# Layer 1's expert tiles: a ring of sixteen gathers, list scatters between causal masks, stores that catch up, final addition ahead of the shared one

## Chip, core and metric

The kernel runs on one core of one Trainium2 chip. The metric is the time of one execution in device microseconds (us). Of three runs the median was 1397.7 us (1397.43 to 1398.0).

## What is computed

Two transformer layers on 16 sequences of 256 tokens, 256 wide, in float32. Layer 0 is a Mamba mixer plus a mixture of eight experts plus a shared FFN. Layer 1, which the change concerns, is causal attention with 16 heads, plus eight experts of inner width 128 of which each token uses two, plus a shared FFN of inner width 256:

```python
xn = _layernorm(x, axis=-1)
x = x + _L1_attn_ref(xn, L1_attn_w_qkv, L1_attn_w_o) + _L1_ffn_ref(xn, ...)
...
scores = jax.nn.softmax(jnp.einsum('th,eh->te', xf, gate_w), axis=-1)
topk_w, topk_i = jax.lax.top_k(scores, K)
...
hgated = jax.nn.silu(g) * u
eo = jnp.einsum('eti,eih->eth', hgated, wd)
y = jnp.einsum('te,eth->th', cw, eo)
shared = jax.nn.silu(xf @ sg) * (xf @ su) @ sd
return (y + shared)
```

## The kernel before, in words

Every engine has an instruction stream written out by hand; semaphores tie them together. Nothing reorders them, so an instruction that waits holds up all that stands behind it on its engine. The names: PE is TensorE, ACT ScalarE, DVE VectorE, POOL GpSimd, SP SyncE.

**Attention of layer 1** runs in turns, and a turn works on several sequences at different stages. In TensorE's stream the front of a sequence's scores and the back of the one before interleave. Turns 17 and 18 are the last with causal masks: in turn 17 no new sequence is normalised, in turn 18 only the last sequence is left. POOL's part of a turn (`attention`, L882) is a list of eight steps; each applies one causal mask (`causal`, two AFFINE_SELECT instructions, L878), which waits for ScalarE's exponentials, and which TensorE's product with the values (`weigh`) waits for. Between the steps stand small DMAs.

**Routing.** Each token's number is written into its experts' lists in HBM by indirect DMAs of POOL, 128 tokens at a time: the scatters (`list_tokens`, L773 to L781; eight for every two sequences). The lists are read back by another indirect DMA (`fetch_lists`, L787), which waits until all scatters of its part have landed. There are two parts in layer 1: sequences 0 to 11 (part 1) and 12 to 15 (part 2). VectorE turns a fetched list into tile tables (`list_floats`, `list_done`), with a small transpose by TensorE between.

**Expert tiles.** 128 tokens of one expert make a tile: tiles 0 to 54 (NH = 55) belong to part 1, tiles 55 to 77 to part 2, 78 in all (N1). For every tile POOL sends two indirect DMAs: a gather of its rows into SBUF (`gather_tile`, L842) and a store of its results to their places in HBM (`store_tile`, L850). Twelve blocks of SBUF form the ring of the gathers (AHEAD1 = 12), so gather j waits until TensorE has transposed tile j - 12. Seven buffers hold results; a result is copied out of PSUM by ScalarE (`y_copy`, L1047), and store j waits for that copy. POOL's loop for the tiles sends gather j, then store j - 13 (BEHIND):

```python
        for j in range(EARLY_GATHERS, N1 + BEHIND[1]):
            ...
            if j < N1:
                gather_tile(1, j)
            if j >= BEHIND[1]:
                store_tile(1, j - BEHIND[1])
```

The first twelve gathers (EARLY_GATHERS) stand between the masks of turns 17 and 18. Behind the attention come the last twelve scatters, the fetch of part 2's list, and then the loop.

TensorE's tile phase has turns too (`last_turns`, L191). In turn t it multiplies tile t - 2 with its expert's gate and up weights, tile t - 4 with the down weights, and transposes tile t (L2142). VectorE copies the weights of the next tile's expert into place (L1492) and forms the gated product (L1504). One sequence's shared FFN follows in turns 2, 8, 14, ..., 74 (UPS), its down product a turn later, added to X by `add_down` (L1430). When part 1's stores have landed, SP loads the results of a sequence back (`load_y1`, L711), and VectorE adds them, weighted, to X (`finish`, L1855, four instructions): the final additions, eight of them in turns 63, 65, ..., 77 (FINALS), the others behind the last tile, where two shared FFNs are left as well. In turns 63, 69 and 75 there is a shared addition and a final one.

Of the kernel before, what the change touches and what calls it, by code (L numbers as in the profile page):

```python
# [18 lines left out]
P = 128  # L19
# [6 lines left out]
DOUBLED = (5, 8, 11, 12, 13)  # L26
LAG = 3
RING = 4
AHEAD1 = 12
EARLY_GATHERS = 12  # L30
YDEEP = 8

BLOCK = 32
# [17 lines left out]
UPS = {6 * n - 4: n for n in range(1, 14)}  # L51
FINALS = {NH + 8 + 2 * n: n for n in range(8)}
EARLY = len(UPS) + 1
BEHIND = 7, 13
MH, MP, MS, TAPS = 4, 64, 64, 4
PIECES = 3
I0, I1S, I1 = 512, 256, 128
# [164 lines left out]
def program(nc, ctx, a, out):  # L222
# [3 lines left out]
    def sem(name):  # L226
        return ctx.enter_context(nc.semaphore(name))
# [3 lines left out]
    def ev(name, credit=0, step=1, by=None, base=0):  # L231


        first = name not in named
        if first:
            named[name] = sem(name)
        e = Event(named[name], credit, step, base)
        if first and by:
            engines.setdefault(by, []).append(e)
        return e  # L240
# [41 lines left out]
    class Area:  # L282
# [5 lines left out]
        def take(self, *shape):  # L288
# [115 lines left out]
    CT = [SG[1][:, :], CT1]  # L404
    WM = HTt[0][:, :, :].rearrange("p i (a t) -> p (i a) t", t=P).rearrange("p (c h) t -> p c h t", h=MH)
    XG = ([XN[v % 2][:, v // 2, :] for v in range(RING)],
          [sh_dn[:, v, :] for v in range(I0 // P)] + [y[u][:, c, :] for y in (Y1, Y2) for u in range(2) for c in range(CH)])
    assert len(XG[1]) == AHEAD1
    XGT = [xT[u][:, :, 0:P] for u in range(2)]
    sh_flat = sh_gu[:, :, :].rearrange("p k n -> p (k n)")  # L410
# [55 lines left out]

    FF = [ffn_events(0, I0 // P, 0), ffn_events(1, I1S // P, NSEQ * I0 // P)]

    def expert_events(l):
        b = l * NJ  # L470
        x = {name: ev(f"expert_{name}", credit, 1, eng, b) for name, credit, eng in (
            ("xt", RING, "tensor"), ("xtc", 1, "scalar"), ("g", 2, "tensor"),
            ("sg", 1, "scalar"), ("h", 2, "vector"), ("dn", 2, "tensor"), ("yo", 2, "scalar"))}
        x["wg"] = ev("expert_wg", 0, 1, None, l * WHOLE)
        x["wu"], x["u"] = ev(f"expert_wu"), ev(f"expert_u", 1, 1, "tensor")
        x["got"] = [ev(f"expert_got{v}", 0, 16, None, (b + RING - 1 - v) // RING if v < RING else 0)
                    for v in range(RING if l == 0 else AHEAD1)]
        x["out"] = [ev(f"expert_out{v}", 0, 16, None, (b + RING - 1 - v) // RING if v < RING else 0) for v in range(YRING[l])]
        return x

# [5 lines left out]
    s_exp2, s_m21, s_placed, s_scratch = (sem(n) for n in ("exp2", "m21", "placed", "route_scratch_free"))  # L486
    s_slots = sem("slots")
    s_zero, s_list, s_turned, s_lidx = (sem(n) for n in ("zero_lists", "list_rows", "list_turned", "list_index"))
    s_scat = [sem(f"list_scatter{g}") for g in range(3)]
    s_table, s_run = sem("table_chain"), sem("run_start")  # L490

    def route_events(l):
# [242 lines left out]
    def _(eng):  # L735
# [37 lines left out]
        def list_tokens(l, m, part, parts):  # L773

            if part == 0:
                RT[l]["slot"].wait(eng, m)
            g = 0 if l == 0 else 2 if m * TB >= SPLIT * CH else 1
            for q in range(part * TB * TOPK // parts, (part + 1) * TB * TOPK // parts):
                k, t = q // TB, m * TB + q % TB
                eng.indirect_dma_start(lists[l], bass.IndirectOffsetOnAxis(slot_l[:, k, t:t + 1], 0),  # L780
                                       tok_i[:, k, t:t + 1], None).then_inc(s_scat[g], 16)  # L781

        def fetch_lists(g):
            n, rows = PARTS[g].tiles, lists[PARTS[g].l].rearrange("(b n) o -> b (n o)", n=P)
            eng.wait_ge(s_scat[g], 16 * PARTS[g].count * TOPK)
            eng.wait_ge(s_lidx, g + 1)
            eng.indirect_dma_start(list_i[0:n, :], None, rows, bass.IndirectOffsetOnAxis(tx_i[0:n, :], 0)).then_inc(s_list, 16)  # L787
            if g == 0:
                m = QUARTERS * MIXED
                eng.indirect_dma_start(list_i[BLOCK_ROW:BLOCK_ROW + m, :], None, rows,  # L790
                                       bass.IndirectOffsetOnAxis(bx_i[0:m, :], 0)).then_inc(s_list, 16)
# [45 lines left out]
        def gather_tile(l, j):  # L837

            x, ring = EX[l], len(EX[l]["got"])
            x["xt"].wait(eng, j, ring)  # L840
            col = list_column(j) if l == 0 else j
            x["got"][j % ring].mark(eng.indirect_dma_start(  # L842
                XG[l][j % ring], None, xn_rows[l], bass.IndirectOffsetOnAxis(slot_tok[:, col:col + 1], 0)))

        def store_tile(l, j):

            x, g = EX[l], 0 if l == 0 else 2 if j >= NH else 1
            x["yo"].wait(eng, j)
            col = list_column(j) if l == 0 else j
            x["out"][j % YRING[l]].mark(eng.indirect_dma_start(  # L850
                y_rows[g], bass.IndirectOffsetOnAxis(slot_row[:, col:col + 1], 0), yo(l, j), None))
# [30 lines left out]
        def attention(c, a, b, d):  # L882
            m, part = ((a.n - 3) // 2, (a.n - 3) % 2) if a and a.n > 2 else (None, 0)
            for step, (r, i, h) in enumerate(((d, 1, 1), (d, 2, 0), (d, 2, 1), (d, 3, 0), (d, 3, 1), (b, 0, 0), (b, 0, 1), (b, 1, 0))):
                if r:
                    causal(r, i, h)
                if step == 4 and c:
                    norm_stage(1, c)
                if m is not None and step < 3:
                    list_tokens(1, m, part * 3 + step, 6)  # L890
                if b and not a:
                    if step == 0:
                        eng.wait_ge(s_slots, 2)
                        for u in range(2):
                            N[1]["stored"][u].wait(eng, SPLIT // 2 - 1)
                        A["comb"].wait(eng, NSEQ - 1)
                    gather_tile(1, step)
                if d and not b and step < 4:
                    gather_tile(1, 8 + step)
            if a and a.n == SPLIT + 2:  # L900
                fetch_lists(1)
        static(NSEQ, 4, attention)

        list_tokens(1, NSEQ // 2 - 2, 1, 2)
        list_tokens(1, NSEQ // 2 - 1, 0, 1)
        fetch_lists(2)
        for j in range(EARLY_GATHERS, N1 + BEHIND[1]):
            if j == NH:
                eng.wait_ge(s_slots, 3)
                for u in range(2):  # L910
                    N[1]["stored"][u].wait(eng, NSEQ // 2 - 1)
            if j < N1:
                gather_tile(1, j)
            if j >= BEHIND[1]:
                store_tile(1, j - BEHIND[1])


    @block.scalar
# [251 lines left out]
    def _(eng):  # L1170
# [690 lines left out]
        for t, stages, up, down, last in last_turns():  # L1861
            tiles(*stages)
            if up:
                for i in range(FF[1]["ni"]):
                    gate_product(1, up, i)
            if down:
                add_down(1, down)
            if last:
                finish(last)
            if t == 5:  # L1870
                list_floats(2)
            if t == 7:
                list_done(2)
            if t == 10:
                table_tiles(2)
            if t == 16:
                table_weights(1)
# [613 lines left out]
```

## Time and profile before

| | |
|---|---|
| median of three runs | 1397.7 us |
| the profiled execution's own time | 1397.34 us |
| its span, first to last instruction | 1395.6 us |
| TensorE busy, share of the span | 94% |
| VectorE, ScalarE, GpSimd busy | 65%, 37%, 47% |
| mean granted TensorE clock | 0.986 |
| layer 1's tile phase (first transpose to last down product) | 1164.4 to 1373 us |

The profile shows one execution. Its page gives busy time by engine and a picture of the span in 40 slices; the trace behind it can be asked for the instructions of one engine in order of time, for who waited for whom, and for busy times in given stretches. In a timeline row stand start, duration, engine, source line, operation, what is written and read, the number of instructions merged into the row, and in brackets the engine's idle time before it and what ended that.

### The profile page before, as it was taken

To read this page: it belongs to the slowest core of one execution; us is meant where nothing else is said; L and a number is where in the kernel's file an instruction comes from. 1 tells how busy PE (TensorE), PEld (TensorE's weight loads), DVE (VectorE), ACT (ScalarE), POOL (GpSimd) and SP (SyncE) were. 2 spreads that over 40 slices of the span, in tenths; PEclk is the share of its full clock that TensorE was granted. 3 is DMA by queue.
4 is the path that set the end of the run, shared out by engine and by line. 5 is a ranking of instruction groups with operands and counts; after the bars stand their busy time and mean duration, and the time that the engine had idled before them with its cause. 6 is when DMAs were issued, how large, how long until landed. Compare 5 with 4: busy or idle time off the path is not lost.

```text
span 1395.6 us, 30111 instructions
## 1 busy us (share of the span) xinstructions
PE 1314.1 (94%) x10668; PEld 1038.9 (74%) x10684; DVE 910.6 (65%) x3115; ACT 510.8 (37%) x1096; POOL 653.8 (47%) x801
## 2 busy tenths in 40 slices
PE   7999999999999999899998889999998988999975
PEld 6888889888888888676666556666665657899974
DVE  4666535555555554599998788888888763333356
ACT  2222132222222222333433455655564544444431
POOL 2457333333333332455554144545544456777762
PEclk9999999999999999999999999999999999999998
DMA  9961941111111114600000201010110011332376
GB/s 340 215 59 33 86 108 50 47 46 47 47 50 50 47 46 156 190 1 0 0 0 0 68 25 48 25 47 25 47 38 18 10 39 28 102 104 99 103 259 223
DMA packets 77446, 102.05 MB, mean 73 GB/s; under 512 B 13021, under 2 KB 65260, under 8 KB 77312
## 3 DMA queue, kind: packets, MB, share of 16 engines
q1 hardware_dynamic: 59200, 62.35, 18.2%
q0 software_dynamic: 18112, 37.93, 8.4%
q8 instruction: 82, 1.34, 0.5%
q14 instruction: 52, 0.43, 0.1%
HBM read 64.26 MB, written 35.98 MB: 72 GB/s over the span
## 4 chain that ended last, share of the span: by engine, by line
PE 84%; DVE 11%; issue 3%; POOL 1%; DMA 0%; ACT 0%; SPq 0%; DVEq 0%; POOLq 0%
PE score L1898 49%; PE mixed L1898 18%; PE side L1898 10%; DVE score L1738 4%; PE side L2142 2%; PE side L1908 1%; DVE ARENA L1746 1%; PE mixed L2352 1%; POOL ARENA L815 1%; DVE WGU L1738 1%; DVE X L1855 1%; DMA sh_gu<-in_sh_gu 0%; DVE ARENA L1757 0%; PE side L2073 0%; DVE stats L1179 0%
## 5 line engine op out<-in xcount | busy, mean ns | idle before, releaser
L1738 DVE CUSTOM_DVE_ANT_0 score<-score,future_b 128x128 f32<-128x128 f32 (+1 forms) x512 | 167.3, 388 | 43.3 <-PE score L1898 42.7
L850 POOL DMA_INDIRECT y_rows<-sh_gu,slot_row x144 | 144.9, 1006 | 78.0 <-ACT sh_gu L1047 42.8
L878 POOL TENSOR_SCALAR_AFFINE_SELECT ARENA<-ARENA 128x256 f32<-128x256 f32 x256 | 102.7, 424 | 158.4 <-ACT ARENA L1087 158.2
L1898 PE MATMUL score<-xT,HT 128*128 128x128 f32 x912 | 167.2, 275 | 0.0
L842 POOL DMA_INDIRECT XN<-xn_rows,slot_tok x66 | 68.8, 1043 | 206.4 <-PE side L2142 191.4
L1087 ACT ACTIVATE ARENA<-score 128x768 f32<-128x768 f32 x128 | 103.9, 811 | 133.9 <-PE score L1898 133.6
L1898 PE MATMUL score<-ARENA 32*128 32x256 f32 (+1 forms) x2048 | 127.1, 354 | 24.3 <-DVE WGU L1738 12.6
L780 POOL DMA_INDIRECT lists<-token_no,w_in x128 | 125.3, 979 | 34.2 <-issue 31.1
L1898 PEld LDWEIGHTS score<-xT,HT 128*128 128x128 f32 x912 | 133.9, 192 | 0.0
L1047 ACT ACTIVATE sh_gu<-mixed 128x256 f32<-128x256 f32 x144 | 55.2, 383 | 207.8 <-PE mixed L1898 207.8
L815 POOL TENSOR_TENSOR ARENA<-tri_le,DT 128x1024 bf16<-128x1024 bf16 x48 | 90.2, 1894 | 87.6 <-PE mixed L1898 34.5
L1504 DVE TENSOR_TENSOR HT<-sh_gu,score 128x128 f32<-128x128 f32 (+1 forms) x135 | 61.5, 455 | 92.9 <-issue 45.4
L1041 ACT ACTIVATE sh_gu<-score 128x128 f32<-128x128 f32 (+1 forms) x144 | 61.1, 424 | 164.2 <-PE score L1898 164.2
L1898 PEld LDWEIGHTS score<-ARENA 32*128 32x128 f32 x2048 | 75.1, 189 | 59.3 <-issue 45.7
L1898 PE MATMUL score<-XT,sh_gu 128*128 128x256 f32 x512 | 115.8, 385 | 0.9 <-DMA sh_gu<-in_sh_gu 0.9
L1898 PEld LDWEIGHTS score<-XT,sh_gu 128*128 128x128 f32 x512 | 98.2, 194 | 14.6 <-DMA sh_gu<-in_sh_gu 1.3
L1898 PE MATMUL mixed<-ARENA,HT 128*128 x456 | 108.8, 382 | 0.0
L1479 DVE COPY xT<-WGU 128x256 f32 x114 | 35.8, 355 | 110.0 <-PE score L1898 109.6
L1898 PE MATMUL score<-xT,WGU 128*128 128x128 f32 x624 | 85.5, 281 | 13.0 <-issue 9.7
L1898 PEld LDWEIGHTS mixed<-ARENA,HT 128*128 128x128 f32 x456 | 82.4, 191 | 16.3 <-issue 7.5
L1425 DVE TENSOR_TENSOR HT<-SG,score 128x256 f32<-128x256 f32 x96 | 39.8, 418 | 81.4 <-ACT SG L947 76.1
L1898 PEld LDWEIGHTS score<-xT,WGU 128*128 128x128 f32 x624 | 80.0, 196 | 16.5 <-issue 11.0
(312 smaller groups left out, 2805.9 us busy)
## 6 DMA issues: line engine op xcount, KB each, us to landing
WGU<-in_gu SPq DMA_DIRECT2D x8, 1024.0 KB, 14.2
WGU<-y_rows SPq DMA_DIRECT2D x32, 256.0 KB, 3.1
ARENA<-y_rows SPq DMA_DIRECT2D x32, 256.0 KB, 3.7
xn_rows<-XN SPq DMA_DIRECT2D x24, 256.0 KB
X<-in_u SPq DMA_DIRECT2D x16, 256.0 KB, 13.0
ARENA<-in_dn SPq DMA_DIRECT2D x8, 512.0 KB
x_parked<-X SPq DMA_DIRECT2D x4, 1024.0 KB
X<-x_parked SPq DMA_DIRECT2D x4, 1024.0 KB
```

Source lines behind the costliest of these rows:

```text
L780: eng.indirect_dma_start(lists[l], bass.IndirectOffsetOnAxis(slot_l[:, k, t:t + 1], 0), tok_i[:, k, t:t + 1], None).then_inc(s_scat[g], 16)
L815: ins = eng.tensor_tensor(MHm[:, a, :, :, :].rearrange("p c h t -> p (c h) t"), tri_le[:, :].unsqueeze(1).broadcast_to([P, CH * MH, P]), a ...
L842: x["got"][j % ring].mark(eng.indirect_dma_start(XG[l][j % ring], None, xn_rows[l], bass.IndirectOffsetOnAxis(slot_tok[:, col:col + 1], 0)))
L850: x["out"][j % YRING[l]].mark(eng.indirect_dma_start(y_rows[g], bass.IndirectOffsetOnAxis(slot_row[:, col:col + 1], 0), yo(l, j), None))
L878: ins = eng.affine_select(out=m, in_=m, compare_op=ALU.is_ge, fill=0.0, base=0, pattern=[[0, 2], [1, P]], channel_multiplier=-1)
L1041: x["sg"].mark(act(se(l, r), bank[r.u][:, 0:w], ACT.Silu))
L1047: x["yo"].mark(act(yo(l, r.n), bank[6 + r.u][:, 0:D], ACT.Copy))
L1087: A["exp"][h].mark(act(PT[i % 2][:, 2 * h:2 * h + 2, :, :].rearrange("p r b q -> p r (b q)"), score[:, 2 * h:2 * h + 2, 0:HALVES * P], ACT ...
L1425: f["ht"].mark(tt(inner_rows(l, r, i), SG[i % 2][:, :], inner(l, r, i, late)[:, SEQ:2 * SEQ], ALU.mult))
L1504: x["h"].mark(tt(het(l, r), parts(se(l, r)), parts(up), ALU.mult))
L1738: ins = eng.tensor_tensor_reduce(s, s, future, -1.0, BIG, ALU.add, ALU.min, NM[:, c, j, at:at + 1])
L1898: return eng.matmul(o, l, r, start=start, stop=stop)
```

## The change

- The ring of layer 1's gathers grows from twelve to sixteen blocks; the four new ones are the buffers `XN`, which layer 1's normalisation used. For the semaphores of the last two blocks it takes those of the scatters of the earlier parts. Round 12 of POOL's loop, the first whose gather goes into the new blocks, waits until the normalised rows have been stored.
- In turn 17 twelve scatters go between the masks (two each in steps 0, 1, 4, 5, 6, 7), and gathers 0 and 1 in steps 2 and 3. Turn 18 sends gathers 2 to 5. The loop behind starts with gather 6, and the fetch of part 2's list stands behind gather 7.
- The stores follow 14 behind the gathers up to round 50; in rounds 51 to 57 two stores go per round, and from then on they are 7 behind.
- On VectorE `finish` stands ahead of `add_down`.

```diff
-AHEAD1 = 12
-EARLY_GATHERS = 12
+AHEAD1 = 16
...
-BEHIND = 7, 13
+BEHIND = 7, 14
+CATCH_UP = 50
...
-          [...] + [y[u][:, c, :] for y in (Y1, Y2) for u in range(2) for c in range(CH)])
+          [...] + [t[:, c, :] for t in (*Y1, *Y2, *XN) for c in range(CH)])
...
-                    for v in range(RING if l == 0 else AHEAD1)]
+                    for v in range(RING if l == 0 else AHEAD1 - 2)]
+        if l == 1:
+            x["got"] += [ev(f"list_scatter{g}", 0, 16, None, count * TOPK) for g, count in ((0, NT), (1, SPLIT * CH))]
...
                 if b and not a:
-                    if step == 0:
-                        eng.wait_ge(s_slots, 2)
-                        for u in range(2):
-                            N[1]["stored"][u].wait(eng, SPLIT // 2 - 1)
-                        A["comb"].wait(eng, NSEQ - 1)
-                    gather_tile(1, step)
+                    if step < 2:
+                        list_tokens(1, NSEQ // 2 - 2, 2 + step, 4)
+                    elif step < 4:
+                        if step == 2:
+                            eng.wait_ge(s_slots, 2)
+                            for u in range(2):
+                                N[1]["stored"][u].wait(eng, SPLIT // 2 - 1)
+                            A["comb"].wait(eng, NSEQ - 1)
+                        gather_tile(1, step - 2)
+                    else:
+                        list_tokens(1, NSEQ // 2 - 1, step - 4, 4)
                 if d and not b and step < 4:
-                    gather_tile(1, 8 + step)
+                    gather_tile(1, 2 + step)
...
-        list_tokens(1, NSEQ // 2 - 2, 1, 2)
-        list_tokens(1, NSEQ // 2 - 1, 0, 1)
-        fetch_lists(2)
-        for j in range(EARLY_GATHERS, N1 + BEHIND[1]):
+        stored = 0
+        for j in range(6, N1 + BEHIND[0]):
+            if j == AHEAD1 - 2 * CH:
+                for u in range(2):
+                    N[1]["stored"][u].wait(eng, NSEQ // 2 - 1)
             if j == NH:
                 eng.wait_ge(s_slots, 3)
-                for u in range(2):
-                    N[1]["stored"][u].wait(eng, NSEQ // 2 - 1)
             if j < N1:
                 gather_tile(1, j)
-            if j >= BEHIND[1]:
-                store_tile(1, j - BEHIND[1])
+            if j == 7:
+                fetch_lists(2)
+            lag = max(BEHIND[1] - max(j - CATCH_UP, 0), BEHIND[0])
+            for n in range(stored, j - lag + 1):
+                store_tile(1, n)
+                stored = n + 1
...
+            if last:
+                finish(last)
             if down:
                 add_down(1, down)
-            if last:
-                finish(last)
```

How it moves the instructions is seen at three places. First POOL behind the last attention turns, from the last gather between masks to the first stores (ARENA holds the masked exponentials, `lists` the lists in HBM, sh_dn, WGU and XN hold ring blocks, y_rows the results). Before:

```order
L878 AFFINE_SELECT ARENA<-ARENA 128x2x128 x2
L842 DMA WGU<-xn_rows,slot_tok 128x256
L878 AFFINE_SELECT ARENA<-ARENA 128x2x128 x2
L842 DMA WGU<-xn_rows,slot_tok 128x256
L878 AFFINE_SELECT ARENA<-ARENA 128x2x128 x2
L842 DMA WGU<-xn_rows,slot_tok 128x256
L878 AFFINE_SELECT ARENA<-ARENA 128x2x128 x2
L842 DMA WGU<-xn_rows,slot_tok 128x256
L878 AFFINE_SELECT ARENA<-ARENA 128x2x128 x2
L780 DMA lists<-token_no,w_in 32768x1 x12
L787 DMA w_in<-lists,table_index 23x128
L842 DMA sh_dn<-xn_rows,slot_tok 128x256 x2
```

The same stretch of POOL now begins with the gathers between masks:

```order
L881 AFFINE_SELECT ARENA<-ARENA 128x2x128 x2
L845 DMA sh_dn<-xn_rows,slot_tok 128x256
L881 AFFINE_SELECT ARENA<-ARENA 128x2x128 x2
L845 DMA sh_dn<-xn_rows,slot_tok 128x256
L881 AFFINE_SELECT ARENA<-ARENA 128x2x128 x2
L783 DMA lists<-token_no,w_in 32768x1 x2
L881 AFFINE_SELECT ARENA<-ARENA 128x2x128 x2
L783 DMA lists<-token_no,w_in 32768x1 x2
L881 AFFINE_SELECT ARENA<-ARENA 128x2x128 x2
L783 DMA lists<-token_no,w_in 32768x1 x2
L881 AFFINE_SELECT ARENA<-ARENA 128x2x128 x2
L783 DMA lists<-token_no,w_in 32768x1 x2
```

Before, the masks of turn 17 alternated with gathers and the twelve scatters stood in a block ahead of the list's fetch; now eight of the twelve are seen between masks (the other four stand in the two steps ahead of these rows); turn 18's masks, with a gather each, two more gathers and the fetch follow.

The second place is POOL's loop, in the rounds around 50 (gathers into sh_dn and WGU, stores from sh_gu into y_rows). Before:

```order
L842 DMA sh_dn<-xn_rows,slot_tok 128x256
L850 DMA y_rows<-sh_gu,slot_row 40960x256
L842 DMA sh_dn<-xn_rows,slot_tok 128x256
L850 DMA y_rows<-sh_gu,slot_row 40960x256
L842 DMA WGU<-xn_rows,slot_tok 128x256
L850 DMA y_rows<-sh_gu,slot_row 40960x256
L842 DMA WGU<-xn_rows,slot_tok 128x256
L850 DMA y_rows<-sh_gu,slot_row 40960x256
L842 DMA WGU<-xn_rows,slot_tok 128x256
L850 DMA y_rows<-sh_gu,slot_row 40960x256
```

And now:

```order
L845 DMA sh_dn<-xn_rows,slot_tok 128x256
L853 DMA y_rows<-sh_gu,slot_row 40960x256
L845 DMA sh_dn<-xn_rows,slot_tok 128x256
L853 DMA y_rows<-sh_gu,slot_row 40960x256 x2
L845 DMA WGU<-xn_rows,slot_tok 128x256
L853 DMA y_rows<-sh_gu,slot_row 40960x256 x2
L845 DMA WGU<-xn_rows,slot_tok 128x256
L853 DMA y_rows<-sh_gu,slot_row 40960x256 x2
L845 DMA WGU<-xn_rows,slot_tok 128x256
L853 DMA y_rows<-sh_gu,slot_row 40960x256 x2
L845 DMA WGU<-xn_rows,slot_tok 128x256
L853 DMA y_rows<-sh_gu,slot_row 40960x256 x2
```

Gather and store alternated through the whole loop; now seven rounds have two stores for one gather.

The third place is VectorE in turn 63 (score is PSUM, ARENA holds the loaded results). Before:

```order
L1504 TENSOR_TENSOR HT<-sh_gu,score 128x128
L1430 TENSOR_TENSOR X<-X,score 128x512
L1855 SCALAR_TENSOR_TENSOR X<-ARENA,cw,X 128x256 x4
L573 TENSOR_LOAD tile_expert
L1492 ISA
L1492 COPY WGU<-WGU 128x512
L1504 TENSOR_TENSOR HT<-sh_gu,score 128x128
```

And now:

```order
L1516 TENSOR_TENSOR HT<-sh_gu,score 128x128
L1867 SCALAR_TENSOR_TENSOR X<-ARENA,cw,X 128x256 x4
L1442 TENSOR_TENSOR X<-X,score 128x512
L576 TENSOR_LOAD tile_expert
L1504 ISA
L1504 COPY WGU<-WGU 128x512
L1516 TENSOR_TENSOR HT<-sh_gu,score 128x128
```

The four instructions of the final addition have gone ahead of the shared addition; the weight copy of the next turn stands behind both in either order.

## Rows read from the trace of the kernel before

**Rows 1.** Windows: stretch, length, busy us of PE, PEld, DVE, ACT, POOL; clock; DMA.

```profile
1215.95:1322.00 106.05, 106.05 (x701) 97.01 (x700) 39.58 (x110) 46.34 (x145) 81.04 (x83) 1.00 0.30 102
...
1331.20:1339.50 8.30, 8.27 (x48) 7.71 (x49) 5.04 (x15) 3.21 (x11) 6.47 (x7) 0.75 0.86 283
1339.50:1372.90 33.40, 29.00 (x182) 25.37 (x181) 19.43 (x53) 12.29 (x38) 17.84 (x19) 1.00 0.65 209
```

**Rows 2.** Timeline of POOL: last scatter, list fetch, store 54, gather 77.

```profile
1168.72 0.96 POOL L780 DMA_INDIRECT lists<-token_no,w_in  x1 [0.30 <-issue]
1177.43 1.19 POOL L787 DMA_INDIRECT w_in<-lists,table_index  x1 [7.75 <-DMA lists<-token_no,w_in]
...
1321.80 1.01 POOL L850 DMA_INDIRECT y_rows<-sh_gu,slot_row  x1 [0.30 <-issue]
...
1346.76 0.97 POOL L842 DMA_INDIRECT WGU<-xn_rows,slot_tok  x1 [0.30 <-issue]
```

**Rows 3.** Timeline of PE: last mask's product, then tile turns 5 to 8.

```profile
1155.35 0.86 PE L1898 MATMUL mixed<-ARENA,WGU 128*32 128x256 f32 x16
...
1175.20 1.06 PE L1898 MATMUL score<-xT,WGU 128*128 128x128 f32 x8
...
1176.75 1.06 PE L1898 MATMUL score<-xT,WGU 128*128 128x128 f32 x8
...
1180.97 1.28 PE L1898 MATMUL score<-xT,WGU 128*128 128x128 f32 x8 [2.52 <-issue]
...
1186.06 3.62 PE L1898 MATMUL score<-XT,WGU 128*128 128x256 f32 x16
```

**Rows 4.** Timeline of DVE: the cast behind the list of part 2.

```profile
1180.32 0.22 DVE L1395 CAST w_in<-w_in 23x128 f32<-23x128 int32 x1 [3.44 <-DMA w_in<-lists,table_index]
```

**Rows 5.** Timeline of PE: transposes of tile 62, then turns 64 to 73.

```profile
1316.92 0.38 PE L2142 MATMUL side<-ident,sh_dn 128*128 128x128 f32 x2
...
1323.86 1.05 PE L1898 MATMUL score<-xT,WGU 128*128 128x128 f32 x8
...
1331.23 2.04 PE L1898 MATMUL score<-xT,WGU 128*128 128x128 f32 x8 [5.66 <-issue]
...
1339.50 3.62 PE L1898 MATMUL score<-XT,WGU 128*128 128x256 f32 x16
...
1349.34 1.13 PE L1898 MATMUL score<-xT,WGU 128*128 128x128 f32 x8 [1.41 <-ACT xT L1035]
...
1353.25 1.13 PE L1898 MATMUL score<-xT,WGU 128*128 128x128 f32 x8 [0.58 <-ACT xT L1035]
```

**Rows 6.** Timeline of ACT: results of tile 0 and tile 54 copied out.

```profile
1175.18 0.38 ACT L1047 ACTIVATE sh_gu<-mixed 128x256 f32<-128x256 f32 x1 [0.16 <-PE mixed L1898]
...
1310.93 0.39 ACT L1047 ACTIVATE sh_gu<-mixed 128x256 f32<-128x256 f32 x1 [0.16 <-PE mixed L1898]
```

**Rows 7.** Timeline of DVE: first final addition; a shared addition six turns later.

```profile
1329.00 1.79 DVE L1855 SCALAR_TENSOR_TENSOR X<-ARENA,cw,X 128x256 f32<-128x256 f32 x4 [4.25 <-DMA ARENA<-y_rows]
...
1346.43 0.69 DVE L1430 TENSOR_TENSOR X<-X,score 128x512 f32<-128x512 f32 x1 [1.79 <-PE score L1898]
```

**Rows 8.** Waits of POOL, 1120.2 to 1134 and 1135.7 to 1154.5: total, times, longest.

```profile
POOL ARENA L878 <- ACT ARENA L1087: 7.7, 4, 3.3
...
POOL ARENA L878 <- ACT ARENA L1087: 3.9, 6, 1.3
```

**Rows 9.** Timeline of POOL: the last causal mask.

```profile
1153.73 0.76 POOL L878 TENSOR_SCALAR_AFFINE_SELECT ARENA<-ARENA 128x256 f32<-128x256 f32 x2
```

**Rows 10.** Gathers: time to landing over the phase; median from 1336 to 1349.

```profile
DMA to landing us min/median/max: 2.7/2.8/4.4
...
WGU<-xn_rows,slot_tok POOLq DMA_INDIRECT x2, 3.8
```

**Rows 11.** The page's costliest groups: count, busy us, mean ns, idle before.

```profile
L1738 DVE CUSTOM_DVE_ANT_0 score<-score,future_b 128x128 f32<-128x128 f32 (+1 forms) x512 | 167.3, 388 | 43.3 <-PE score L1898 42.7
...
L780 POOL DMA_INDIRECT lists<-token_no,w_in x128 | 125.3, 979 | 34.2 <-issue 31.1
```

More of the change, by code:

```diff
@@ L406, in program @@
     XG = ([XN[v % 2][:, v // 2, :] for v in range(RING)],
-          [sh_dn[:, v, :] for v in range(I0 // P)] + [y[u][:, c, :] for y in (Y1, Y2) for u in range(2) for c in range(CH)])
+          [sh_dn[:, v, :] for v in range(I0 // P)] + [t[:, c, :] for t in (*Y1, *Y2, *XN) for c in range(CH)])
     assert len(XG[1]) == AHEAD1
@@ L467, in program @@
     FF = [ffn_events(0, I0 // P, 0), ffn_events(1, I1S // P, NSEQ * I0 // P)]
+    s_scat = [ev(f"list_scatter{g}").sem for g in range(3)]
     def expert_events(l):
@@ L488, in program @@
     s_zero, s_list, s_turned, s_lidx = (sem(n) for n in ("zero_lists", "list_rows", "list_turned", "list_index"))
-    s_scat = [sem(f"list_scatter{g}") for g in range(3)]
     s_table, s_run = sem("table_chain"), sem("run_start")
@@ L902, in _ @@
         static(NSEQ, 4, attention)
-        list_tokens(1, NSEQ // 2 - 2, 1, 2)
-        list_tokens(1, NSEQ // 2 - 1, 0, 1)
-        fetch_lists(2)
-        for j in range(EARLY_GATHERS, N1 + BEHIND[1]):
+        stored = 0
[3 more added lines that the diff above has]
+                    N[1]["stored"][u].wait(eng, NSEQ // 2 - 1)
             if j == NH:
                 eng.wait_ge(s_slots, 3)
-                for u in range(2):
-                    N[1]["stored"][u].wait(eng, NSEQ // 2 - 1)
             if j < N1:
                 gather_tile(1, j)
-            if j >= BEHIND[1]:
-                store_tile(1, j - BEHIND[1])
+            if j == 7:
[4 more added lines that the diff above has]
+                stored = n + 1
+        assert stored == N1
     @block.scalar
```

## The prediction

> **What bounds the kernel now.** I read the stretches by windows first, then POOL's timeline over the last 250 us, then TensorE's and DVE's timelines at each place where TensorE was not busy.
>
> In the middle of layer 1's tile phase TensorE is busy 106.05 of 106.05 us, so nothing can be won there; POOL is busy 81.04 us of it in 83 DMAs [rows 1]. But that is not POOL's whole load: from the list fetch at 1177.43 to gather 77 at 1346.76 lie 131 indirect DMAs, one every 1.29 us, with hardly a wait between [rows 2]. A tile needs two of them, 2.59 us. TensorE goes from the shared FFN of turn 8 (1186.06) to that of turn 62, which follows tile 62's transposes (1316.92), in 131 us for 54 turns, 2.42 us each [rows 3, 5]. So POOL is slightly slower than TensorE, and what POOL starts late stays late. Three waits of TensorE follow from it or from the order on DVE:
>
> 1. After the attention POOL sends twelve scatters (the last at 1168.72), waits 7.75 us until they have landed, and only then fetches the list of the second part [rows 2]. DVE stands in its stream until that list is there (3.44 us, at 1180.32) [rows 4], and TensorE idles 2.52 us at turn 7 [rows 3].
> 2. Store 54, the last of the first part, leaves at 1321.80 [rows 2], although ScalarE copied tile 54's result out at 1310.93 to 1311.32 [rows 6]. The loads behind it feed the first final addition, for which DVE waits 4.25 us and begins at 1329.00 [rows 7]. DVE's weight copies stand behind it, and TensorE idles 5.66 us and then works at half speed for a while: its first eight matmuls take 2.04 us instead of 1.13, and the granted clock of the stretch is 0.75 [rows 1, 5].
> 3. Where a turn has both a shared addition and a final one (turns 63, 69, 75), DVE waits 1.79 us for TensorE's shared product [rows 7], adds, then makes the final addition (four instructions, about 1.8 us), and the next weight copy comes late: TensorE waits 1.41 us at 1349.34, and the same again one cycle of six turns later [rows 5].
>
> **The change, term by term.** Time is counted against the profiled execution: 1397.34 us, span 1395.6; the median of the runs is 0.36 us higher. "Turn" and "tile" are as in the text above.
>
> *Scatters into the attention's turn 17.* The twelve scatters go between the causal masks, ten early gathers out or later. After the masks POOL has 151 DMAs left instead of 157. The fetch then comes at about 1160 with its scatters long landed, and wait 1 goes. Plain turns are 1.55 us apart (1175.20, 1176.75) [rows 3]; so turn 7 would start at 1178.30, turn 8, with the list's transpose ahead of it (0.2), at 1180.05, and the FFN at 1181.6. It started at 1186.06. Gain **4.4 us**; bounds 2.5 (the idle time alone) and 4.5.
>
> What it costs: turn 17 has six DMAs more, 7.7 us of POOL. The first two scatters fall into waits for ScalarE that were there anyway: 7.7 us in four waits [rows 8]. The last four cost 5.2 us against 3.9 us in six waits [rows 8], so the masks from there on come up to 1.3 us later. The last mask started at 1153.73 and takes 0.76 [rows 9]; it would end at 1155.8, and the product that needs it started at 1155.35 [rows 3]. With a little for the signal I take **0.7 us** lost; bounds 0 (TensorE's own chain hides it) and 7.7 (nothing hides it, rival B). The gathers that move from turn 17 to later are not missed: the first tile uses gathers 0 to 5, all sent by the end of the masks.
>
> *Ring of sixteen, stores 14 behind, catching up.* After the masks POOL can send gathers 6 to 15 at once and then waits for tile 0's result, copied at 1175.18 to 1175.56 [rows 6], 1176.3 with the 0.7. From there it runs without a stop: store 36 (72 DMAs on) at 1269.3, then seven turns with two stores each, so that store 54 comes 29 DMAs later: 1306.7. The tile's result is there at 1311.3 less 3.7 (4.4 won, 0.7 lost), 1307.6. So store 54 leaves at about 1307.7, where the old order would, shifted by 3.7, give 1318.1. From store 54 to the first addition's start are 7.2 us now (1321.80 to 1329.00) [rows 2, 7]: the data are there at 1314.9. DVE, with the final addition now ahead of the shared one, wants them at 1324.75 (where its wait began) less 2.4 for the shared addition with its wait, less 3.7: 1318.6. They are 3.7 us early, so wait 2 goes. Without it the FFN of turn 68 would start five pitches after turn 64's start, 1323.86 + 7.75 = 1331.6, not 1339.50 [rows 5]: 7.9 us. A final addition in a plain turn still costs what it costs at 1353.25, 0.58 idle and some restart, 0.75 [rows 5]; this now shows at turn 67 too. Gain **7.2 us**; bounds 5.7 and 7.9.
>
> *The swap of the two additions.* In turns 69 and 75 the final addition fits into the 1.79 us wait. Gain 1.4 each, **2.8 us**; bounds 0 and 3.1. Turn 63's share is in the term before.
>
> *What the catch-up costs.* With stores 7 behind, POOL waits for results, and gather 62 leaves only behind store 54, at 1309.0. It needs 0.97 to be issued and 2.8 to land, or 3.8 once the loads and stores of the final additions run beside it [rows 2, 10]: 1312.8 to 1313.8. Tile 62's transposes start at 1316.92 less 3.7, 1313.2 [rows 5]. POOL's pair then loses 0.17 us a tile on TensorE until a shared FFN gives it back, so the tight places are the last tile before each FFN, tiles 62, 68 and 74. Between 0 and 1 us each; I take **1.3 us** in all. Bounds 0 and 4.8 (landing at the longest seen, 4.4).
>
> Behind turn 75 nothing changes: the last stores wait for results as before, and DVE and the two late FFNs are as long as they were.
>
> Sum: 1397.34 - 4.4 - 7.2 - 2.8 + 0.7 + 1.3 = 1384.9; 1385.3 on the median's scale. I say **1385.0**.
>
> *A rule that speaks against the scatters.* Among all 128 scatters, of which 116 are sent in stretches where DVE is at work, POOL takes 979 ns for one; with DVE nearly idle, at 1168.72, 0.96 us [rows 2, 11]. So the price of a scatter does not depend on DVE here, and that price stands in the sum. The Trainium skill, page SBUF — State Buffer, section "SBUF: two separate sides", warns that DVE's two-port operations lock POOL out of writing descriptors, with an example of some 620 ns alone against 3100 ns beside a copy. By that example, an estimate, twelve scatters would cost 30 us more, and the kernel would need 1415.
>
> **The rivals.**
> A, the catch-up does not catch up: store 54 leaves as late against TensorE as now, because POOL's DMAs take longer or wait for results. For it: POOL reaches store 54 less than 1 us ahead of the result. Against: 3.7 us of reserve behind it. It gives back up to 7.2 us: 1388.5 to 1392.
> B, the masks pay in full: TensorE waits for the masks of turns 17 and 18, up to 7.7 us where I took 0.7: 1386.5 to 1392. Against: the waits of rows 8.
> A and B together leave under 2.8 us of gain, no change.
> C, scatters are held beside DVE: each of the twelve waits for one DVE instruction of the commonest kind there, 388 ns [rows 11]; 4.7 us, so 1389.6. Against: the 979 ns. This is the skill's rule at the price that rows allow.
> D, the slower side: in turns 51 to 81 gathers come short in turn after turn, TensorE pauses in each, and its granted clock falls to 0.75 as in the stretch behind the long stall, that is, for a part of the time to 1.2 instead of 2.4 GHz. Those turns lasted 75 us; at 0.75 they last 25 us more: 1385 + 25 = 1410. It decides when a gather lands over 1 us late in several turns running. Against: from 1339.50 to 1372.90 TensorE also paused every few turns, was busy 29.00 of 33.40 us, and the clock stayed at 1.00 [rows 1].
>
> **How the numbers follow.** My forecast, all three waits gone: 0.70, between 1381 and 1388.5 by the bounds of the terms. A 0.12, B 0.08, C 0.03, A with B 0.03, D 0.04. The range from 1381 to 1392 takes in A, B and C and leaves out D and the joint case, and some of the forecast's own error. A measurement of this kernel can tell about 0.2%, 2.8 us, from no change: faster by more is 0.93, within it 0.03, slower 0.04.
>
> **What would show it.** In the profile after: the list fetch near 1160 without a wait for scatters; no DVE wait for the list; no TensorE idle at turn 7; store 54 within 1 us of its result's copy; the first final addition without a wait for its loads; shared additions without a wait for TensorE in turns 63, 69 and 75; gather-bound waits of TensorE below 2 us in sum. I am wrong if turns 17 and 18 grow by over 2 us, if DVE waits for loads at turn 63 again, or if TensorE waits for gathers at many turns behind turn 60.

## The result, and the profile after

The change takes **1385.0 us**, median of four runs (1383.26 to 1387.43), against 1397.6 us for the kernel before (four runs, 1396.87 to 1398.0): a ratio of 0.992 [0.9905, 0.9935]. The interval of the ratio lies clear of 1. The profiled execution of the change took 1387.43 us, with a span of 1385.7 and a mean clock of 0.988.

The two profiled spans differ by 9.9 us only, because this execution comes to attention turn 17, the first place that the change touches, 4.18 us later than that of before. What is compared below are therefore stretches from turn 17 on, between landmarks in TensorE's timeline: the router's counting products in turn 17 (1122.92 before, 1127.10 after), the last product of the attention with the values (1155.35, 1158.85), the transposes of tiles 8, 62, 64, 68, 70, 74 and 76, the first of the two shared FFNs behind the last tile ("late FFN"), and the end.

First POOL's timeline of the change: a scatter between masks, the list fetch, stores 0 and 54.

```profile
1126.64 0.96 POOL L783 DMA_INDIRECT lists<-token_no,w_in  x1 [0.30 <-issue]
...
1161.37 1.17 POOL L790 DMA_INDIRECT w_in<-lists,table_index  x1 [0.31 <-issue]
...
1179.24 0.99 POOL L853 DMA_INDIRECT y_rows<-sh_gu,slot_row  x1 [7.79 <-ACT sh_gu L1059]
...
1310.76 0.96 POOL L853 DMA_INDIRECT y_rows<-sh_gu,slot_row  x1 [0.44 <-ACT sh_gu L1059]
```

The fetch no longer waits for scatters [rows 2]; POOL's wait now lies where it harms nobody, ahead of tile 0's result. Store 54 waits for ScalarE's copy of its own tile: POOL has caught up completely. TensorE's timeline of the change at the last mask, at the tile turns 5 and 7, and from turn 66 to the transposes of tile 68:

```profile
1158.85 0.86 PE L1910 MATMUL mixed<-ARENA,WGU 128*32 128x256 f32 x16 [0.20 <-POOL ARENA L881]
...
1178.60 1.06 PE L1910 MATMUL score<-xT,WGU 128*128 128x128 f32 x8
...
1181.69 1.06 PE L1910 MATMUL score<-xT,WGU 128*128 128x128 f32 x8
...
1326.14 1.06 PE L1910 MATMUL score<-xT,WGU 128*128 128x128 f32 x8
...
1328.43 1.13 PE L1910 MATMUL score<-xT,WGU 128*128 128x128 f32 x8 [0.58 <-ACT xT L1047]
...
1332.26 0.44 PE L2154 MATMUL side<-ident,WGU 128*128 128x128 f32 x2 [0.55 <-DMA WGU<-xn_rows,slot_tok]
```

The idle 2.52 us at turn 7 [rows 3] and the 5.66 us at turn 65 [rows 5] are gone. What is left are small waits: 0.58 us at turn 67, where DVE's weight copy stands behind a final addition (the row names ScalarE; DVE's copy ran from 1327.91 to 1328.33, and r10 below, without that final addition, has no wait there), 0.55 for gather 68 and, six turns later, 0.80 for gather 74. DVE's timeline of the change shows why the long waits went: the list's cast and the first final addition no longer wait for data [rows 4, 7], and the shared addition behind it no longer waits for TensorE.

```profile
1180.21 0.21 DVE L1407 CAST w_in<-w_in 23x128 f32<-23x128 int32 x1
...
1321.37 1.79 DVE L1867 SCALAR_TENSOR_TENSOR X<-ARENA,cw,X 128x256 f32<-128x256 f32 x4
1323.23 0.69 DVE L1442 TENSOR_TENSOR X<-X,score 128x512 f32<-128x512 f32 x1
```

The stretches in us, for all profiles of this study (a column is the time between two landmarks; "tile 8 to 62" was 131.1 to 131.2 everywhere, and 62 to 64 was 8.3 except for scatters-back, 8.8):

| kernel | turn 17 to last product | to tile 8 | 64 to 68 | 70 to 74 | 76 to late FFN | 62 to late FFN | late FFN to end | turn 17 to end |
|---|---|---|---|---|---|---|---|---|
| before | 32.43 | 30.49 | 14.09 | 8.65 | 8.43 | 55.98 | 22.70 | 272.68 |
| change | 31.75 | 26.08 | 7.90 | 7.99 | 6.82 | 47.63 | 21.98 | 258.60 |
| r0 change again | 31.75 | 26.07 | 7.68 | 7.45 | 6.83 | 46.83 | 22.89 | 258.70 |
| r8 change, third | 33.15 | 26.07 | 7.73 | 7.51 | 6.82 | 47.00 | 22.24 | 259.61 |
| r1 no swap | 31.76 | 26.08 | 8.72 | 8.61 | 8.43 | 50.57 | 22.24 | 261.81 |
| r2 no catch-up | 31.76 | 26.08 | 12.42 | 7.33 | 6.82 | 51.39 | 22.40 | 262.78 |
| r3 ring of 12 | 31.75 | 26.08 | 7.48 | 7.47 | 6.82 | 46.69 | 21.93 | 257.61 |
| r6 scatters back | 31.09 | 32.69 | 8.49 | 7.18 | 6.83 | 47.88 | 21.97 | 264.72 |
| r4 swap alone | 33.30 | 32.60 | 14.71 | 7.10 | 6.91 | 53.54 | 21.98 | 272.60 |
| r5 scatters alone | 31.81 | 26.07 | 12.04 | 8.78 | 8.44 | 54.07 | 21.93 | 265.06 |
| r7 gathers ahead | 31.75 | 26.08 | 7.05 | 7.08 | 6.82 | 45.77 | 21.91 | 256.67 |
| r9 gathers ahead again | 33.13 | 26.07 | 7.16 | 7.17 | 6.82 | 45.96 | 23.17 | 259.49 |
| r10 finals moved | 33.14 | 26.07 | 6.20 | 6.18 | 6.83 | 44.02 | 21.90 | 256.29 |
| r11 finals moved, ring 12 | 34.81 | 26.07 | 6.20 | 6.18 | 6.82 | 44.01 | 22.05 | 258.10 |

From turn 17 to the end the change saves 272.68 - 258.60 = 14.08 us: 0.7 in the masks' turns, 4.4 up to tile 8, 8.35 from tile 62 to the late FFN, 0.7 behind it (tiles 8 to 62 took 0.1 longer).

### The profile page after: what moved, and what is told of

Same layout as the page of the kernel before. It is cut to its first block, busy times and chain, and to the rows that moved or that the text cites. A ratio compares the mean times of both kernels' runs of the same rounds, so it can differ in the third digit from the quotient of the medians.

```text
span 1385.7 us, 30127 instructions
## 1 busy us (share of the span) xinstructions
PE 1315.5 (95%) x10684; PEld 1036.9 (75%) x10684; DVE 911.9 (66%) x3115; ACT 510.8 (37%) x1096; POOL 654.4 (47%) x801
## 4 chain that ended last, share of the span: by engine, by line
PE 79%; DVE 10%; issue 5%; POOL 4%; DMA 1%; ACT 0%; SPq 0%; DVEq 0%; POOLq 0%
PE score L1910 46%; PE mixed L1910 17%; PE side L1910 10%; DVE score L1750 4%; PE side L2154 2%; PE side L1920 1%; PE mixed L2364 1%; POOL lists L783 1%; DVE ARENA L1758 1%; DVE WGU L1750 1%; POOL ARENA L818 1%; DVE X L1867 1%; POOL WGU L845 1%; POOL ARENA L881 0%; DVE ARENA L1769 0%
## 5 line engine op out<-in xcount | busy, mean ns | idle before, releaser
L845 POOL DMA_INDIRECT XN<-xn_rows,slot_tok x84 | 86.5, 1030 | 211.2 <-PE side L2154 191.9
L959 ACT ACTIVATE SG<-score 128x256 f32<-128x256 f32 x96 | 36.7, 383 | 145.3 <-PE score L1910 139.4
L1910 PE MATMUL score<-xT 128*128 128x128 f32 x456 | 88.3, 275 | 1.0 <-ACT xT L1047 1.0
```

Source lines behind the costliest of these rows:

```text
L845: x["got"][j % ring].mark(eng.indirect_dma_start(XG[l][j % ring], None, xn_rows[l], bass.IndirectOffsetOnAxis(slot_tok[:, col:col + 1], 0)))
L1910: return eng.matmul(o, l, r, start=start, stop=stop)
```

## The experiments

The chips of these runs were less steady than that of the result: the kernel before took 1403.69 us there in the median (1398.22 to 1416.73) beside r0 to r3, 1401.14 (1395.29 to 1410.37) beside r4 to r7, and 1405.0 (1399.24 to 1410.74) beside r8 to r11. Ratios are to these, and differences of 1 to 3 us between two kernels are not resolved by them. The table's stretches resolve more: the eleven profiles with the scatters between the masks agree within 0.01 us up to tile 8, and the three of the change within 0.6 us where gathers come late. The first column varies with the granted clock (see the end of the document), and the last but one with the last output DMA, which ends 2.5 to 3.7 us after the last addition.

**r0, the change again.** 

> The changed kernel itself, for the spread on one chip. All theories: 1385 us, within 1383.5 to 1387; the two waits of TensorE for gathers, at tiles 68 and 74, come again with 0.3 to 1 us each, and turn 63 has no wait for loads.

1394.28 us (1388.34 to 1397.06), ratio 0.9914 [0.9879, 0.9948], which agrees with the result's 0.992; the time itself is above the expected range, as the kernel before is slower beside it too. Gather 68 came 0.32 us late; ahead of tile 74 the trace names no wait for a gather. Turn 63 has no wait for loads, as expected.

**r1, no swap.** On VectorE the shared addition is ahead of the final one again:

```diff
-            if last:
-                finish(last)
             if down:
                 add_down(1, down)
+            if last:
+                finish(last)
```

> The shared addition ahead of the final one again, all else as changed. Theory (the final addition fills the wait for the shared product): in turns 63, 69 and 75 VectorE waits 1.8 us again and TensorE about 1.4 us at turns 65, 71, 77; 4.4 us in sum, less some 1 us of the waits for gathers, which a later TensorE does not need: 3 to 4.5 us above the changed kernel, 1388 to 1389.5. Rival (the early stores alone free turn 63 and the order does not matter): as the changed kernel, 1385.

1394.61 us, ratio 0.9935 [0.9906, 0.9964]. The waits are back at turns 65, 71 and 77. TensorE's timeline of r1:

```profile
1329.17 1.13 PE L1910 MATMUL score<-xT,WGU 128*128 128x128 f32 x8 [1.33 <-ACT xT L1047]
...
1346.20 1.13 PE L1910 MATMUL score<-xT,WGU 128*128 128x128 f32 x8 [1.37 <-ACT xT L1047]
```

At 1363.09 it is 1.37 us again. The releaser named is ScalarE's copy, but that ended at 1328.32, 0.85 us before TensorE went on at 1329.17. What came last is DVE's weight copy (1328.65 to 1329.07): the shared addition stands first again, waits 1.79 us for TensorE's product until 1326.34, and the final addition and the copy follow it. From tile 62 to the late FFN r1 takes 50.57, the change 46.83 to 47.63: the swap is worth 2.9 to 3.7 us, and the rival, that the order does not matter, is out. In r1 no gather is late: TensorE wants them later.

**r2, no catch-up.** The stores stay 14 behind:

```diff
-        for j in range(6, N1 + BEHIND[0]):
+        for j in range(6, N1 + BEHIND[1]):
...
-            lag = max(BEHIND[1] - max(j - CATCH_UP, 0), BEHIND[0])
+            lag = BEHIND[1]
```

> Stores 14 behind to the end, all else as changed. Theory (store 54 must leave early for the first final addition): store 54 leaves some 8 us later, the first final addition waits about 4.5 us for its loads, TensorE idles about 4 us at turn 65 and restarts slowly, while the waits for gathers at tiles 68 and 74 vanish: 3 to 6 us above the changed kernel, 1388 to 1391. Rival (the earlier start of POOL is enough): 1385, or 1383.5 without the waits for gathers.

1395.69 us, ratio 0.9921 [0.9892, 0.9949]. VectorE's and then TensorE's timeline of r2 show the old stall:

```profile
1330.78 1.79 DVE L1867 SCALAR_TENSOR_TENSOR X<-ARENA,cw,X 128x256 f32<-128x256 f32 x4 [4.41 <-DMA ARENA<-y_rows]
```

```profile
1333.75 2.05 PE L1910 MATMUL score<-xT,WGU 128*128 128x128 f32 x8 [4.09 <-issue]
```

Eight matmuls take 2.05 us instead of 1.06: the granted clock is 0.50 from 1333.70 to 1336.60, the lower of TensorE's two levels, as behind the stall of before [rows 1, 5]. The stretch 64 to 68 is 12.42 us, 4.5 to 4.7 more than with the catch-up; from tile 62 on it is 3.8 to 4.6, as gather 74 is not late here. The rival, that POOL's earlier start is enough, is out.

**r3, ring of twelve.** AHEAD1 = 12 and no blocks of XN, with all else as in the change:

```diff
-AHEAD1 = 16
+AHEAD1 = 12
...
-          [...] + [t[:, c, :] for t in (*Y1, *Y2, *XN) for c in range(CH)])
+          [...] + [t[:, c, :] for t in (*Y1, *Y2) for c in range(CH)])
```

> A ring of twelve blocks instead of sixteen, all else as changed. Theory (POOL waits for tile 0's result before store 0 in any case, and later a gather's block has long been free when its turn in POOL's stream comes): no difference, 1384 to 1386. Rival (the four more gathers at the start are what lets POOL reach store 54 in time): POOL's loop starts four DMAs, 5 us, later, turn 63 waits again: 1386.5 to 1390.

1393.26 us (1385.15 to 1395.53), ratio 0.9892 [0.9847, 0.9937]. No stretch is longer than in the profile of the change. POOL's timeline of r3, gather 12 and store 0:

```profile
1178.06 1.15 POOL L843 DMA_INDIRECT sh_dn<-xn_rows,slot_tok  x1 [1.47 <-PE side L2152]
...
1188.23 0.99 POOL L851 DMA_INDIRECT y_rows<-sh_gu,slot_row  x1 [6.53 <-ACT sh_gu L1057]
```

POOL does wait 1.47 us for a block, but the wait for tile 0's result behind it is shorter in return, 6.53 us instead of 7.79, and store 54 leaves 5.33 us ahead of tile 62's transposes in both kernels. **The four new blocks bring nothing here**; the catch-up works with twelve.

**r4, the swap alone**, in the kernel before (the diff of r1 the other way round).

> The kernel before with the final addition ahead of the shared one, nothing else. Theory: turns 71 and 77 lose their waits, 1.5 us each; at turn 63 the loads are as late as before and the shared addition now comes behind the wait, 0.6 us worse: 1395 to 1396. Rival (order does not matter while stores are late): 1397.5.

1398.52 us, ratio 0.9969 [0.9948, 0.999]. 70 to 74 fell by 1.55 us and 76 to the late FFN by 1.52; 64 to 68 grew by 0.62, as expected, as there the loads hold the final addition anyway (TensorE idles 6.29 us). So without the catch-up the swap has two places to act, with it three. From turn 17 on this profile is hardly shorter than that of before all the same (272.60 against 272.68): its masks' turns took 0.9 us longer, and the stretch to tile 8 took 2.1 us longer, as POOL waited 8.74 us for its scatters.

**r5, the scatters alone**: the kernel before with the scatters between the masks as in the change, the list fetch behind gather 7, stores 13 behind, ring of twelve, no swap. **r6, the scatters back**: the change, with the gathers between the masks and the twelve scatters behind them:

```diff
-                    if step < 2:
-                        list_tokens(1, NSEQ // 2 - 2, 2 + step, 4)
...
-                    else:
-                        list_tokens(1, NSEQ // 2 - 1, step - 4, 4)
+                    gather_tile(1, step)
...
+        list_tokens(1, NSEQ // 2 - 2, 1, 2)
+        list_tokens(1, NSEQ // 2 - 1, 0, 1)
+        fetch_lists(2)
-        for j in range(6, N1 + BEHIND[0]):
+        for j in range(12, N1 + BEHIND[0]):
```

> The kernel before with the twelve scatters between the masks and the list's fetch behind gather 7; ring of twelve, stores 13 behind, old order of additions. Theory: the wait for the list at turn 7 goes (4.4 us), masks cost 0.5 to 0.7, and POOL, which starts store 0 some 6 us earlier, reaches store 54 about 2.4 us earlier against TensorE, which shortens the wait at turn 63 to about 2 us: 1390 to 1392. Rival (the list's wait is hidden or comes back as another): 1396 to 1398.

> The scatters in a block behind the masks again, twelve gathers between the masks, all else as changed. Theory: the wait for the list at turn 7 comes back, 4.4 less 0.5 for the masks; POOL reaches store 54 some 2 us later against TensorE, still in time for turn 63; waits for gathers grow by 1 to 2 us: 1389 to 1391. Rival (the ring of sixteen and the catch-up bring all of it): 1385.

r5: 1395.53 us, ratio 0.9956 [0.9932, 0.9979]; the stretch to tile 8 is 26.07, as in the change. DVE's wait for the loads at turn 63 falls from 4.25 to 2.48 us; store 54 leaves 1.27 us earlier against tile 62's transposes, not the 2.4 us expected. r6: 1394.2 us, ratio 0.9953 [0.9923, 0.9983]; the stretch is 32.69. POOL's and TensorE's timelines of r6:

```profile
1180.21 1.19 POOL L790 DMA_INDIRECT w_in<-lists,table_index  x1 [9.63 <-DMA lists<-token_no,w_in]
```

```profile
1184.28 2.05 PE L1906 MATMUL score<-xT,WGU 128*128 128x128 f32 x8 [4.92 <-issue]
```

The scatters took 9.63 us to land here, not 7.75 [rows 2], TensorE idled 4.92 us and then ran eight matmuls at half speed. So the scatters between the masks are worth 30.49 - 26.08 = 4.4 us against the profile of before, and 6.5 and 6.6 against r4 and r6; what they remove varies from run to run. What they cost: the masks' turns take 31.75 us in the change, 31.09 in r6, whose clock falls at the same place: 0.66.

**r7 and r9, gathers ahead.** Once the first part's stores are out, three gathers more than in the change go ahead of the stores:

```diff
-        for j in range(6, N1 + BEHIND[0]):
+        for j in range(6, N1 + BEHIND[0] + 3):
...
-            lag = max(BEHIND[1] - max(j - CATCH_UP, 0), BEHIND[0])
+            lag = max(BEHIND[1] - max(j - CATCH_UP, 0), BEHIND[0]) + min(max(j - NH - BEHIND[0] + 1, 0), 3)
```

> As changed up to store 54; then three gathers go without a store, so that stores follow 10 behind. Theory (with 7 behind, the last gather ahead of each shared FFN comes short): TensorE's waits for gathers at tiles 68 and 74 vanish, 1.3 to 2 us below the changed kernel: 1382.5 to 1384. Rival (the waits only move to the final additions, or stores of the last tiles come late): 1385 or more.

> The change once more, as the yardstick on the same chip for the three runs beside it. From the router's counting products of turn 17 to the end it took 258.6 and 258.7 us in two profiles: 258.6 again, with the stretches 64 to 68 at 7.7 to 7.9 us and 70 to 74 at 7.45 to 8.0 us, where gathers 68 and 74 come 0.3 to 0.8 us late. If these waits were an accident of one chip, both stretches would be 7.1 us.

> The change with three gathers more ahead of the stores once the first part's are out. Theory (the gathers of tiles 68 and 74 are late because POOL has caught up with the stores too far): both stretches, 64 to 68 and 70 to 74, are 7.1 us and the kernel is 1.0 to 2.0 us faster than the change beside it. Rival (it only pushes the last store later, which the last final addition waits for): the same two stretches, but the end later by as much, no gain.

r7: 1386.13 us (1383.59 to 1390.04), ratio 0.9888 [0.9864, 0.9911]. On another chip r8, the change, took 1388.88, ratio 0.9896 [0.9865, 0.9928], and r9, the kernel of r7, 1387.59, ratio 0.9872 [0.9842, 0.9902]. Both waits for gathers are gone: 64 to 68 takes 7.05 and 7.16 us, 70 to 74 7.08 and 7.17, where the change has 7.7 to 7.9 and 7.45 to 8.0. From tile 62 to the late FFN that is 0.9 to 1.9 us; the runs' times point the same way without proving it. The wait at turn 73 grew a little, from 0.59 to 0.66 and 0.75 us. The end of r9 is 1.2 us longer than that of the profile of the change, but not through a late store: in both the last additions end at 1383.1 with the late FFN at 1363.6 to 1363.7, and only the last output DMA takes longer.

**r10 and r11, the final additions moved.** As r7, and VectorE's final additions at other turns, in those with a shared FFN ahead of the gated product, with three loads of results sent up front by SP instead of two; r11 with the ring of twelve.

```diff
-FINALS = {NH + 8 + 2 * n: n for n in range(8)}
+FINALS = {t: n for n, t in enumerate((63, 67, 68, 69, 73, 74, 75, 77))}
```

> As the run before, and the eight final additions sit at turns 63, 67, 68, 69, 73, 74, 75 and 77, in the turns with a shared FFN ahead of DVE's gated product, and three loads are issued up front. Theory (the 0.58 us for which TensorE waits at turn 67, and the 0.59 us at turn 73, are DVE's, which has final and shared additions in one turn): both go, 64 to 68 and 70 to 74 come to 6.3 to 6.5 us, and the time is 1.0 to 1.5 us under the kernel with gathers ahead alone. Rival (DVE is as full as before over these turns, so the wait only moves to turns 69 and 75): the sum of the stretches from 62 to the late FFN stays at 52.9 us, no gain.

> As the run before, with the ring of twelve blocks in place of sixteen. Theory (the ring holds nothing back: POOL is limited by its issue pitch, not by free blocks): the same within 0.3 us in every stretch. Rival (three gathers more ahead of the stores need the four blocks): the gathers from tile 62 on wait for blocks, TensorE waits at tiles 68 and 74, 1 to 2 us later.

r10: 1385.89 us (1381.66 to 1391.86), ratio 0.987 [0.9835, 0.9905]. r11: 1390.91 (1383.51 to 1395.22), ratio 0.9884 [0.9853, 0.9915]. Both repeat 6.20 and 6.18 us in the two stretches, 44.0 from tile 62 to the late FFN (the 52.9 in the expectation was a slip; r7's sum is 45.8). In r9 TensorE waits 0.58 us at turn 67 (1330.01), as in the change. TensorE's timeline of r10, turn 67 and the shared FFN of turn 68:

```profile
1326.57 1.06 PE L1910 MATMUL score<-xT,WGU 128*128 128x128 f32 x8
...
1329.66 3.62 PE L1910 MATMUL score<-XT,WGU 128*128 128x256 f32 x16
```

In r10 no final addition stands in turns 65 and 71. Those of turns 67 and 68 run from 1328.18 to 1329.89 and from 1330.42 to 1332.13; the second, and the weight copy behind the first, lie under the shared FFN's 3.62 us of matmuls, which need nothing from them. By the stretches r10 is the fastest version here, 2.8 to 3.6 us under the change from tile 62 on; by time its interval overlaps that of the change beside it. The ring of twelve again makes no difference from tile 8 on. Of the 12.5 us by which r11's profile is longer than r10's, 10.7 lie ahead of turn 17 and 1.7 in it.

## Why the prediction was right, and where it missed

The forecast was 1385.0 us, and 1385.0 was measured. That the two agree to the tenth is luck: the four runs of the change spread over 4.2 us, and some terms below came out larger or smaller in other runs. What is not luck is that the three waits went, each at its place and by about what was reckoned. From the profiles, term by term:

- **Scatters into turn 17, gain 4.4:** 4.41 from the last product to tile 8, the fetch without its wait, no DVE wait, no idle at turn 7. Shown by r5 (alone) and r6 (taken back). That it is 6.5 and 6.6 us against r4 and r6, above the bound of 4.5, says that the 7.75 us of the profile of before was a mild case, and that the term was sized from that one execution.
- **Masks, cost 0.7:** TensorE waits for masks twice, 0.33 us (at 1151.26) and 0.20 us. Profiles whose clock falls at the same places differ by 0.66 us (the change and r6), 0.72 (r8 and before) and 1.51 (r11 and r4; in r11 TensorE waits 1.15 us at 1162.51). So the size was right in two cases and half of what it cost in the third. POOL's waits for ScalarE took the rest up: the masks wait 4.6 us in three instead of 7.7 in four, and then not at all instead of 3.9 in six [rows 8]. Rival B is out.
- **Catch-up, gain 7.2, before the gathers' cost:** in r7, where no gather is late, 64 to 68 takes 7.05 us, 7.04 less than before; in the change 6.2 to 6.4 less, the rest being the gathers' term. What it is made of was not told apart in the prediction: with the scatters moved alone the stretch is 12.04 (r5), 2.05 less than before, since store 54 then leaves earlier against TensorE; with the catch-up missing it is 12.42 (r2), with the swap missing 8.72 (r1). Store 54 left 0.28 us after its tile's copy ended, and 5.33 us ahead of tile 62's transposes, where 5.5 was predicted (1307.7 and 1313.2) and before it left 4.88 us behind them. Rival A is out.
- **The step that missed is the ring in that term.** The prediction reckoned the ring of sixteen and the catch-up as one gain, and let POOL send gathers 6 to 15 ahead of store 0. POOL stops behind gather 14 (1170.52), as store 0 stands in round 14, and r3 and r11 show that the ring's share is nothing.
- **Swap, gain 2.8 at turns 69 and 75:** 1.55 and 1.52 alone (r4); in the change 1.6 at turn 75, and 0.6 to 1.2 at turn 69, as gather 74 then sets the end there. Alone it comes to the bound of 3.1; turn 63's share is 0.8 to 1.0 more (r1).
- **Gathers, cost 1.3:** 0.55 + 0.80 us in the profile of the change, but 0.32 in r0 and 0.40 + 0.34 in r8; none at tile 62. r7 and r9, which take these waits away, gain 0.9 to 1.9.
- **Behind turn 75 nothing:** from the late FFN to the end of the last addition it is 19.39 us before and in the change. The stretch to the end varied from 21.9 to 23.2 us between kernels alike there; the 0.7 us that the profile of the change shows is within that.

The sum of the terms was 12.4 us; the medians differ by 12.6, the profiles from turn 17 on by 14.08, of which 0.7 at the end is the output DMA, and the masks' turns were 0.7 shorter instead of 0.7 longer, since the granted clock fell twice in turn 17 of before and once in the change (before, the products at 1124.09 took 1.66 us; the change took 0.94 for them). Rival C is out as well: in the change DVE is busy 6.6 to 7.2 of 10 us beside the first eight of the twelve scatters (the windows at the end of the document) and 4.7 of 5.5 us beside the last four, the twelve took 0.95 to 0.99 us each, and the mean over 128 is 979 ns as before [rows 11]. This line of the page of the change gives count, busy us, mean ns and idle time:

```profile
L783 POOL DMA_INDIRECT lists<-token_no,w_in x128 | 125.3, 979 | 34.7 <-issue 30.4
```

The Trainium skill, page SBUF — State Buffer, section "SBUF: two separate sides", lets DVE's two-port operations lock POOL out of writing descriptors; the masks' turns here show none of it. Rival D did not come: in the windows of the change the clock stayed at 1.00 from turn 64 on, with the short waits in them. Start and length, busy us of PE, PEld, DVE, ACT and POOL, clock, DMA:

```profile
1323.00:1332.50 9.50, 8.37 (x61) 7.23 (x61) 7.51 (x20) 4.41 (x14) 7.37 (x8) 1.00 0.79 227
1332.50:1363.70 31.20, 28.77 (x182) 25.18 (x181) 18.75 (x50) 12.14 (x37) 20.79 (x22) 1.00 0.75 242
```

## What to carry to other kernels

A queue that is as slow as the engine it feeds, as POOL's was here, hardly makes up a delay that it starts with; look for the one late item that somebody waits for (here store 54) and reorder the queue for it alone, then check which of the items that were put back (gathers 68 and 74) is now last. Two steps in one engine's stream, one that waits for data and one that has its data, belong in the order that lets the second run in the first one's wait, and a long step belongs under a stretch in which the engine behind it needs nothing. Where the code ahead of a change varies by more than the change's parts are worth, compare stretches between landmarks of one engine's timeline, not spans.

## What the runs showed of the hardware that was not expected

The masks' turns have the same instructions on TensorE in every kernel, yet they took 31.1 to 34.8 us, and the three profiles of the one kernel 31.75 to 33.15. The scatters between the masks account for 0.7 to 1.5 us of the first span; the rest, and all of the second, goes with the granted clock. Windows of the first and of the third profile of the change over turn 17 (columns as above):

```profile
1124.00:1134.00 10.00, 7.95 (x104) 5.61 (x97) 7.22 (x45) 3.78 (x7) 7.15 (x11) 1.00 0.10 12
1134.00:1144.00 10.00, 7.11 (x98) 4.13 (x100) 6.59 (x35) 3.60 (x5) 7.19 (x12) 0.86 0.07 18
```

```profile
1133.00:1143.00 10.00, 8.37 (x87) 5.58 (x87) 5.97 (x36) 3.30 (x5) 6.58 (x10) 0.83 0.11 12
1143.00:1153.00 10.00, 7.21 (x90) 3.95 (x86) 6.88 (x35) 3.24 (x4) 6.83 (x11) 0.83 0.06 16
```

In the first the clock fell once, in the third twice. The sixteen score products behind the same idle 0.90 us took 0.94 us in the one (at 1128.29) and 1.67 in the other (at 1136.29), on the two levels of 2.4 and 1.2 GHz. So behind the same idle times of TensorE the clock falls in one run and not in the next, and the fall that the third profile has in addition costs 1.4 us. The Trainium skill, page TensorE: Matmul & The Clock Gate, section "Part 1: The HAM clock gate", says that the same kernel has a different number of slow matmuls at its start from run to run; these profiles agree, here in the middle of a kernel.

Second, behind twelve scatters in a row POOL waited 7.75 us for their landing in one profile (before), 8.74 in another (r4) and 9.63 in a third (r6). Between the first and the third this made 2.4 us of difference in TensorE's idle time at turn 7 and 2.2 us in the stretch. What made the landing take longer, no run here shows.
